# Fetching the picked heads' query and output bias rows with GpSimd, and a new order of steps on every engine

**Profile.** The page is one execution under the profiler, slowest core; times in us unless marked ns, Lnnn a source line. Parts: engine busy times, 40 slices in busy tenths (PEclk is TensorE's granted clock), DMA queues, the critical chain, the costliest instruction groups (busy, mean ns, idle before and its releaser), DMA issues.

```text
span 160.4 us, 2637 instructions; the slowest of 8 cores (159.1 to 160.4 us)
## 1 busy us (share of the span) xinstructions
PE 149.3 (93%) x884; PEld 122.6 (76%) x884; DVE 104.7 (65%) x326; ACT 64.4 (40%) x205; POOL 15.6 (10%) x28
## 2 busy tenths in 40 slices
PE   6989999999999988789999998999979999999991
PEld 6658899979978853457876786578858989998880
DVE  0073575126948596898779986778354585768994
ACT  3015133953555353895048003147136250482020
POOL 8120110001000010100110001000001051310000
PEclk9999999999999999999999999999999999999999
DMA  4999999999580599300000000111200011020001
GB/s 113 242 295 294 215 298 358 335 343 331 223 267 3 137 274 254 124 0 0 6 0 0 0 0 0 67 39 64 46 3 0 6 33 33 0 69 0 0 0 65
DMA packets 6436, 18.19 MB, mean 113 GB/s; under 512 B 772, under 2 KB 2968, under 8 KB 6040
## 3 DMA queue, kind: packets, MB, share of 16 engines
q1 hardware_dynamic: 5512, 16.73, 34.9%
q10 hardware_dynamic: 720, 0.79, 1.7%
q0 software_dynamic: 192, 0.52, 1.1%
HBM read 17.25 MB, written 0.79 MB: 112 GB/s over the span
## 4 chain that ended last, share of the span: by engine, by line
PE 77%; DMA 7%; ACT 6%; DVE 4%; issue 2%; ACTq 1%; DVEq 0%; SPq 0%; POOL 0%
PE psum L529 72%; DMA x_loaded<-in_x_in 4%; DMA room_late_tile<-rel_rows 2%; PE psum L554 2%; DMA rel_rows<-room_late_tile 2%; PE psum L689 1%; ACT room_late_tile L1048 1%; ACT room_probs_tile L978 1%; DVE probs_columns_tile L1293 1%; ACT room_late_tile L1011 1%; PE psum L788 1%; ACT probs_columns_tile L986 1%; ACT room_late_tile L1060 1%; PE psum L807 1%; ACTq L1074 1%
## 5 line engine op out<-in xcount | busy, mean ns | idle before, releaser
L529 PE MATMUL psum<-normed_columns_tile,w_slot 128*128 128x128 f32 x256 | 30.9, 276 | 0.0
L529 PEld LDWEIGHTS psum<-normed_columns_tile,w_slot 128*128 128x128 f32 x256 | 30.2, 192 | 0.8 <-issue 0.5
L529 PE MATMUL psum<-w_slot,hidden_columns_tile 128*128 128x256 f32 x128 | 29.7, 381 | 0.3 <-issue 0.2
L529 PEld LDWEIGHTS psum<-w_slot,hidden_columns_tile 128*128 128x128 f32 x128 | 23.4, 190 | 4.4 <-issue 1.7
L956 ACT ACTIVATE hidden_columns_tile<-psum,packed_weights 128x128 f32<-128x128 f32 x64 | 17.9, 378 | 12.7 <-PE psum L529 12.6
L500 POOL TENSOR_TENSOR rstd_tile<-rstd_tile,minus_half 128x1 f32<-128x1 f32 (+1 forms) x12 | 6.9, 577 | 98.5 <-DVE rstd_tile L1115 98.5
L1458 DVE SCALAR_TENSOR_TENSOR residual_rows_tile<-psum,gates_tile,residual_rows_tile 128x256 f32<-128x256 f32 x30 | 13.8, 481 | 2.5 <-PE psum L529 1.8
L529 PE MATMUL psum<-spline_weights,room_late_tile 128*128 128x256 f32 x64 | 14.4, 381 | 0.0
L529 PEld LDWEIGHTS psum<-spline_weights,room_late_tile 128*128 128x128 f32 x64 | 12.0, 190 | 2.2 <-issue 0.6
L529 PE MATMUL psum<-packed_weights,normed_columns_tile 128*128 128x512 f32 (+3 forms) x40 | 10.8, 398 | 0.1
L978 ACT ACTIVATE room_probs_tile<-psum,neg_max_tile 128x256 f32<-128x256 f32 x16 | 7.4, 470 | 5.8 <-DVE neg_max_tile L1286 5.8
(11 more groups left out here) (181 smaller groups left out, 224.2 us busy)
## 6 DMA issues: line engine op xcount, KB each, us to landing
w_slot<-in_units SPq DMA_DIRECT2D x16, 512.0 KB, 11.2
packed_weights<-in_packed SPq DMA_DIRECT2D x1, 2711.5 KB, 26.0
spline_weights<-in_spline_w SPq DMA_DIRECT2D x2, 1024.0 KB, 22.6
first_weights<-in_opening SPq DMA_DIRECT2D x6, 128.0 KB, 5.7
packed_weights<-in_packed SPq DMA_DIRECT2D x1, 512.0 KB, 8.7
rel_rows<-room_late_tile SPq DMA_DIRECT2D x2, 256.0 KB, 2.3
bias_rows<-in_rows SPq DMA_DIRECT2D x1, 328.5 KB, 8.2
ctx_columns<-in_ctx_t ACTq DMA_DIRECT2D x2, 128.0 KB, 3.7
```

The source lines that it names most:

```text
L529: return pe.matmul(o, a, b, start=start, stop=stop)
```

**Starting point.**

| | before |
|---|---|
| median of 3 runs | 164.01 us (162.33 to 180.93) |
| time of the profiled execution | 162.11 us |
| span of its slowest core | 160.4 us (cores: 159.1 to 160.4) |
| PE busy | 149.3 us, 93% |
| DVE busy | 104.7 us, 65% |
| ACT busy | 64.4 us, 40% |
| POOL busy | 15.6 us, 10% |
| chain that ended last | PE 77%, DMA 7%, ACT 6%, DVE 4% |

**Computes.**

```python
x = x + tanh(g_xattn[0]) * masked_attention(ln(x), ctx)          # block a
x = x + tanh(g_ffn[0]) * depth_gated_experts(ln(x))              # block b
x = x + tanh(g_xattn[1]) * kan(attention(ln(x), ctx))            # blocks c and kan
x = x + tanh(g_ffn[1]) * block_d(ln(x))                          # blocks d and f

def block_d(src):                                               
    src = src + _moa(_layer_norm(src, ln1_w, ln1_b), ...)
    return src + _moe_ffn(_layer_norm(src, ln2_w, ln2_b), ...)   # two of 16 experts

def _moa(x, gate_w, q_w, q_b, k_w, k_b, v_w, v_b, o_w, o_b, rel_table):
    gates = _topk_gates(x @ gate_w, KA)                          # 2 of 8 heads, softmax over the two
    q = (einsum('bsd,edh->bseh', x, q_w) + q_b) * HD ** (-0.5)
    k = x @ k_w + k_b
    v = x @ v_w + v_b
    scores = einsum('bqeh,bkh->beqk', q, k)
    rel_s = einsum('bqeh,rh->beqr', q, rel_table)
    rel_idx = clip(pos[None, :] - pos[:, None], -MAXP, MAXP) + MAXP
    scores = scores + take_along_axis(rel_s, rel_idx[None, None], axis=-1)
    p = softmax(scores, axis=-1)
    ctx = einsum('beqk,bkh->bqeh', p, v)
    out = einsum('bqeh,ehd,bqe->bqd', ctx, o_w, gates)
    return out + einsum('bqe,ed->bqd', gates, o_b)
```

**Patch.** The query biases are no longer added by a matmul with a transposed one-hot matrix. GpSimd fetches, for each row and each of its two picked heads, the row of `bias_q` from DRAM with an indirect transfer (`d_fetch:0`), and TensorE turns these rows and the picked queries into the same PSUM columns. The output biases are fetched in the same way (`d_fetch:1`), and VectorE adds them to the residual rows, weighted by the gates (`d_bias`). The steps `d_one_hot` of TensorE and ScalarE and `d_columns` of both are gone, as are the two tables of biases in SBUF and their loads. The lists of steps of TensorE, VectorE, ScalarE and GpSimd stand in a new order; the number of unread matmuls is the same. Of the lists, the part around block d is shown.

```diff
@@ -95,60 +95,60 @@
 
 ORDER = {
     "PE": """
...
-        kan_idle:0/0 kan_idle:0/1 kan_idle:1/0 d_turn/0 kan_base/1 d_values_gate/0 d_keys/0 d_query:0/0
-        d_query:1/0 kan_mm:0/1 kan_mm_lower:0/1 kan_mm:1/1 kan_mm_lower:1/1 d_one_hot/0 d_picked/0 kan_idle:1/1
-        d_turn/1 d_rel:0/0 d_rel:1/0 d_values_gate/1 d_query:0/1 d_keys/1 d_query:1/1 d_one_hot/1 d_scores/0
-        scores_idle:0/0 d_columns/0 d_picked/1 d_probs:0/0 d_probs:1/0 d_values:0/0 d_rel:0/1 d_rel:1/1
-        d_values:1/0 d_columns/1 d_scores/1 heads_idle:0/0 d_heads:0/0 d_heads:1/0 d_sum:0/0 d_sum:1/0 d_probs:0/1
-        scores_idle:0/1 d_probs:1/1 d_values:0/1 heads_idle:0/1 f_turn/0 d_values:1/1 f_gate/0 f_up:0/0
-        d_heads:0/1 f_up:1/0 d_heads:1/1 d_sum:0/1 d_sum:1/1 f_up:2/0 f_down:0/0 f_up:3/0 f_turn/1 f_down:1/0
...
+        kan_idle:0/1 kan_idle:1/1 d_turn/0 kan_base/1 d_values_gate/0 d_query:0/0 d_query:1/0 kan_mm:0/1
+        kan_mm_lower:0/1 kan_mm:1/1 kan_mm_lower:1/1 d_keys/0 d_picked/0 d_rel:0/0 d_turn/1 d_rel:1/0 d_values_gate/1
+        d_query:0/1 d_query:1/1 d_keys/1 scores_idle:0/0 d_scores/0 d_picked/1 d_probs:0/0 d_rel:0/1 d_probs:1/0
+        d_rel:1/1 d_values:0/0 d_values:1/0 heads_idle:0/0 d_scores/1 d_heads:0/0 scores_idle:0/1 d_heads:1/0
+        d_sum:0/0 d_sum:1/0 d_probs:0/1 d_probs:1/1 heads_idle:0/1 d_values:0/1 f_turn/0 d_values:1/1 f_gate/0
+        f_up:0/0 f_up:1/0 f_down:0/0 d_heads:0/1 d_heads:1/1 f_down:1/0 d_sum:0/1 d_sum:1/1 f_up:2/0 f_up:3/0
+        f_turn/1 f_down:2/0 f_down:3/0 f_gate/1 f_up:0/1 f_up:1/1 f_down:0/1 f_down:1/1 f_up:2/1 f_down:2/1
...
     """,
     "DVE": """
...
-        d_values_gate/0 d_best/0 kan_spline:0/1 kan_lower:0/1 kan_spline:1/1 kan_lower:1/1 d_one_hot/0 d_pick:0/0
-        d_pick:1/0 src_stats/1 moa_norm/1 d_turn/1 d_rel/0 d_values_gate/1 d_best/1 d_gates/0 d_one_hot/1
-        d_pick:0/1 d_pick:1/1 d_scores:0/0 d_scores:1/0 d_probs/0 d_factors/0 d_gates/1 d_rel/1 src_norm/0
-        d_spread:0/0 d_spread:1/0 d_heads/0 d_scores:0/1 d_scores:1/1 d_out/0 d_probs/1 ff_stats/0 ff_norm/0
-        d_factors/1 f_turn/0 d_spread:0/1 f_gate/0 d_spread:1/1 d_heads/1 f_best/0 f_base/0 f_spread/0 src_norm/1
-        d_out/1 ff_stats/1 ff_norm/1 f_down:0/0 f_turn/1 f_gate/1 f_best/1 f_spread/1 f_down:1/0 f_base/1
...
+        d_turn/0 kan_within:0/1 kan_within:1/1 src_norm/0 d_values_gate/0 kan_spline:0/1 d_best/0 d_one_hot/0
+        kan_lower:0/1 kan_spline:1/1 kan_lower:1/1 d_pick:0/0 d_pick:1/0 src_stats/1 moa_norm/1 d_turn/1 d_rel/0
+        d_gates/0 d_values_gate/1 d_best/1 d_one_hot/1 d_pick:0/1 d_pick:1/1 d_scores:0/0 d_scores:1/0 d_probs/0
+        d_factors/0 d_rel/1 d_gates/1 d_spread:0/0 d_spread:1/0 d_heads/0 d_scores:0/1 d_scores:1/1 d_bias/0 d_out/0
+        ff_stats/0 d_probs/1 ff_norm/0 f_turn/0 d_factors/1 f_gate/0 f_best/0 d_spread:0/1 d_spread:1/1 f_spread/0
+        d_heads/1 src_norm/1 d_bias/1 f_base/0 f_down:0/0 f_down:1/0 d_out/1 ff_stats/1 ff_norm/1 f_turn/1 f_down:2/0
...
     """,
     "ACT": """
...
-        kan_squares:1/1 d_keys/0 d_one_hot/0 d_picked/0 d_turn/1 d_gates/0 d_rel/0 d_keys/1 d_one_hot/1
-        d_columns/0 d_scores:0/0 d_scores:1/0 d_picked/1 d_probs/0 d_gates/1 d_spread:0/0 d_rel/1 d_spread:1/0
-        d_heads/0 d_scores:0/1 d_scores:1/1 d_columns/1 d_probs/1 f_turn/0 d_spread:0/1 d_spread:1/1 d_heads/1
-        f_spread/0 f_up:0/0 f_up:1/0 f_turn/1 f_spread/1 f_up:0/1 f_up:2/0 f_up:1/1 f_up:3/0 f_up:2/1 f_up:3/1
...
+        kan_silu/1 kan_distance:0/1 d_turn/0 kan_distance:1/1 kan_squares:0/1 kan_squares:1/1 d_gates/0 d_keys/0
+        d_picked/0 d_turn/1 d_rel/0 d_keys/1 d_scores:0/0 d_picked/1 d_scores:1/0 d_probs/0 d_gates/1 d_rel/1
+        d_spread:0/0 d_spread:1/0 d_heads/0 d_scores:0/1 d_scores:1/1 d_probs/1 f_turn/0 d_spread:0/1 d_spread:1/1
+        f_spread/0 f_up:0/0 f_up:1/0 d_heads/1 f_turn/1 f_spread/1 f_up:2/0 f_up:0/1 f_up:1/1 f_up:2/1 f_up:3/1
+        f_up:3/0
     """,
     "POOL": """
-        clear_keys zero_padding a_power/0 a_power/1 b_power/0 b_power/1 c_power/0 c_power/1 kan_power/0
-        kan_power/1 src_power/0 src_power/1 d_fill/0 d_fill/1 ff_power/0 f_fetch/0 ff_power/1 f_fetch/1
+        clear_keys zero_padding a_power/0 a_power/1 b_power/0 b_power/1 c_power/0 c_power/1 kan_power/0 kan_power/1
+        src_power/0 d_fetch:0/0 src_power/1 d_fill/0 d_fetch:0/1 d_fill/1 d_fetch:1/0 d_fetch:1/1 ff_power/0
+        f_fetch/0 ff_power/1 f_fetch/1
     """,
     "SP": """
         d_rel/0 d_shear/0 d_rel/1 d_shear/1 finish/1 finish/0
...
@@ -208,11 +208,9 @@
         W1 = [sb(f"w1_slot{k}", [P, W1_COLS]) for k in range(SLOTS)] * 2
         W2 = [sb(f"w2_slot{k}", [P, W2_COLS]) for k in range(SLOTS)] * 2
         ROW = sb("bias_rows", [P, NROWS])
-        NPAD = HD + 2 * 256 + T * (P + RANKS * P)
-        PAD = sb("zero_padded", [P, NPAD])
-        BQ, BE, BO = PAD[:, 0:HD], PAD[:, 128:384], PAD[:, 384:640]
-        gT = [PAD[:, 640 + t * P:640 + (t + 1) * P] for t in range(T)]
-        OHT = [PAD[:, 896 + t * 256:896 + (t + 1) * 256] for t in range(T)]
+        PAD = sb("zero_padded", [P, 256 + T * P])
+        BE = PAD[:, 0:256]
+        gT = [PAD[:, 256 + t * P:256 + (t + 1) * P] for t in range(T)]
         ident = sb("ident", [P, P])
         iota_f = sb("iota_f", [P, EF])
         iota_u = sb("iota_u", [P, EF], I32)
@@ -273,6 +271,7 @@
         HW = each("depth_weighted", [P, P])
         NM = each("mask_floor", [P, 256])
         LG = each("logits", [P, EF])
+        heads, query_rows = each("picked_heads", [P, RANKS], U32), each("picked_query_rows", [P, RANKS * HD])
         picks, picked_rows = each("picked_experts", [P, 2], U32), each("picked_bias_rows", [P, 2 * 256])
         top, topi, topf = each("top8", [P, 8]), each("top8_index", [P, 8], U32), each("top8_index_f", [P, 8])
         gw, gs = each("top_weights", [P, E0]), each("top_sum", [P, 1])
@@ -330,7 +329,7 @@
         keys_part, fold_part = sem("keys_part"), sem("fold_part")
         wv0_in, small_in, c_keys_in, wq_in, late_in = (
             sem(n) for n in ("wv0_in", "small_in", "c_keys_in", "wq_in", "late_in"))
-        rows_in, biases_in, spline_in = sem("rows_in"), sem("biases_in"), [sem(f"spline_in{g}") for g in range(KGROUPS)]
+        rows_in, spline_in = sem("rows_in"), [sem(f"spline_in{g}") for g in range(KGROUPS)]
         expert_bias_in = sem("expert_bias_in")
         w1_in = [sem(f"w1_in{u}") for u in range(UNITS)]
         w2_in = [sem(f"w2_in{u}") for u in range(UNITS)]
@@ -386,9 +385,8 @@
         d_top = signal("d_top", "DVE", "d_best")
         d_exp = signal("d_exp", "ACT", "d_gates")
         oh_ready, oh_gates = signal("oh_ready", "DVE", "d_one_hot"), signal("oh_gates", "DVE", "d_gates")
-        head_gates = signal("head_gates", "DVE", "d_gates")
-        oht_mm, oht_ready = signal("oht_mm", "PE", "d_one_hot"), signal("oht_ready", "ACT", "d_one_hot")
-        dgt_mm, dgt_ready = signal("dgt_mm", "PE", "d_columns"), signal("dgt_ready", "ACT", "d_columns")
+        heads_found, query_rows_fetched, head_rows_fetched = (
+            signal("heads_found", "DVE", "d_best"), per_tile("query_rows_fetched"), per_tile("head_rows_fetched"))
         qd_mm, picked = signal("qd_mm", "PE", "d_query"), signal("picked", "DVE", "d_pick")
         qs_mm, qs_ready = signal("qs_mm", "PE", "d_picked"), signal("qs_ready", "ACT", "d_picked")
         rel_mm = signal("rel_mm", "PE", "d_rel")
@@ -447,8 +445,6 @@
             for g in range(KGROUPS):
                 sp.dma_start(SW[:, g * KGROUP:(g + 1) * KGROUP].rearrange("p k l c o -> p (k l c o)"), spline_w[g]
                              ).then_inc(spline_in[g], 16)
-            sp.dma_start(BQ[0:EA, :], bias_q).then_inc(biases_in, 16)
-            sp.dma_start(BO[0:EA, :], bias_o).then_inc(biases_in, 16)
             load_packed("base", late_in)
             for u in range(E0, UNITS):
                 load_unit(u)
@@ -510,6 +506,14 @@
                 nc.gpsimd.tensor_copy(BS[t][:, :, beyond], RELR[t][:, :, edge:edge + 1].broadcast_to((P, RANKS, P))
                                       ).then_inc(rel_filled.sem, 1)
 
+            def d_fetch(t, k):
+                pool.wait_ge(*heads_found.at(t, 1))
+                table, rows, n, fetched = ((bias_q, query_rows, HD, query_rows_fetched), (bias_o, picked_rows, 256, head_rows_fetched))[k]
+                for r in range(RANKS):
+                    nc.gpsimd.indirect_dma_start(rows[t][:, r * n:(r + 1) * n], None, table,
+                                                 bass.IndirectOffsetOnAxis(ap=heads[t][:, r:r + 1], axis=0)
+                                                 ).then_inc(fetched[t], 16)
+
             def f_fetch(t):
                 pool.wait_ge(*index_ready.at(t, 1))
                 for r in range(2):
...
@@ -749,25 +753,13 @@
                 n = EH * HD
                 rows_of(PS[t][:, half, :], XT[t], q_w[:, :, half * n:(half + 1) * n]).then_inc(qd_mm.sem, 1)
 
-            def d_one_hot(t):
```

(91 more changed lines are left out.)

13 lines of the change are left out of this document (1 added, 12 removed).

**Estimate beforehand.** TensorE, busy 93% of the span, was taken to bound the kernel, though not where the change acts. Terms -0.3 - 0.2 - 0.6 + 0.5 - 0.7 = -1.3 us took 164.0 to about 162.7 us, range 160.4 to 165.0.

**Effect.** Change in run time: +0.72%.

The kernel became slower by 0.7%: 163.64 us median of 20 runs against 162.60 us of the kernel before on the same chips, a ratio of 1.0072 with a 95% interval of 1.0044 to 1.0101. The time lies inside the forecast range; the direction was not the one forecast. Ratios and mean spans leave out the few slow executions, in most of which the cores of one die ran at a lower clock; on the chip of the last two experiments cores 0 to 3 did so in nearly every execution, and there only cores 4 to 7 are compared.

A forecast was written before the change was run, and what follows sets the result against it.

The forecast's parts named there:

- one-hot and query-bias work: Block d, TensorE: one-hot transposes and bias matmuls removed, 1.2 us in all, of which 0.3 counted in TensorE's closed stretch.
- the output bias's matmul: TensorE's closed stretch: tile 1's output-bias matmul goes, counted as 0.2 us faster.
- ScalarE copies tile 1's relative scores sooner: Block d: ScalarE copies them before spreading tile 0's heads, which took 0.88 us of the chain; 0.6 us faster.
- VectorE's additions: Tile 0's two weighted output-bias additions, ahead of the second layer norm: about 0.9 us, partly covered, counted 0.5 us slower.
- the new order of the earlier blocks: Blocks ahead of block d: the rest of the new order may give some 0.7 us.
- the other four terms: One-hot and query-bias work -0.3, output bias's matmul -0.2, sooner copy of relative scores -0.6, VectorE's additions +0.5 us.
- A 256-column matmul was priced at 0.23 us: TensorE's bias work: sixteen such matmuls took 3.63 us, so one costs 0.23 and a 128-column one about half.
- VectorE's picks and the round trip through DRAM set the pace: Between 96 and 113 us these, not TensorE, were held to limit, so most of its removed work would not count.
- they land before the picks end: Block d: the fetches were to land 2.8 us after issue, before VectorE's picks end.
- the named way to the slower side: Tile 1's query biases, requested behind GpSimd's fill, land after the picks and delay the DRAM round trip; time near 166 us.

The follow-up runs named there:

- the last two experiments: The changed kernel with old early order and filling, without output biases: 159.18 us; the kernel before with only the late order new: 160.37 us (means, cores 4 to 7).

**Why the prediction was wrong.**

The prediction held that the fetches would take work off TensorE and that the new order would help as well: -0.3 us for one-hot and query-bias work, -0.2 for the output bias's matmul, -0.6 because ScalarE copies tile 1's relative scores sooner, +0.5 for VectorE's additions, -0.7 for the new order of the earlier blocks; in sum 1.3 us faster. Measured was 0.7% slower (1.0044 to 1.0101), about 1.2 us. That 163.64 us lies in the stated range of 160.4 to 165.0 is luck in part: the forecast started from 164.0 us, the median of three executions, and the kernel before measured 162.60 over twenty.

**The main cause: the order of the early blocks.** The kernel before, with nothing changed but the order of the steps ahead of block d, took 1.0065 of its time (1.0040 to 1.0090), its mean core 1.22 us longer. With those steps back in the old order and everything else of the change kept, the kernel took 1.0008 (0.9980 to 1.0035). Inside the new early order one stage, up to block b's first down matmul, grew by 0.94 us on every core, and it holds one new wait: ScalarE builds block c's keys, 3.80 us, ahead of the first hidden layer of block b, and TensorE stands for 0.8 us at 25 us in the trace. With the keys alone put back that stage was 4.09 us instead of 4.96, but the next one grew by 0.82: TensorE then waited for the next expert's weights (up to 0.6 us) or for the PSUM bank that the keys occupy (up to 0.8 us), on every core one or both. That kernel took 1.0036 (1.0015 to 1.0057), an interval that overlaps the changed kernel's. So the order as a whole is shown as the cause; that the keys are the main part of it rests on the trace, and a pair of unread matmuls of 0.87 us that the new order also moves was not tested alone.

**The step that failed** is the term "the rest of the new order may give some 0.7 us in the earlier blocks". It rested on no row. It had to be worked out by following a step that moved: the keys cost 3.80 us of ScalarE in any order, and in the new list the hidden layer, which TensorE needs next, comes behind them. The diff and the trace of before held all of that. With this term at +1.1 (0.65% of the time) instead of -0.7 and the others as forecast, the sum is 0.5 us slower. The rest of the 1.2 us is that the other four terms, in sum -0.6, did not come out on the slowest core: together they measured +0.1 us (1.0008; -0.3 to +0.6), though the mean core was 0.50 us shorter.

**TensorE's work: mis-sized, and on the path where it was held to be off it.** A 256-column matmul was priced at 0.23 us by a row of 16. The records count double: the six matmuls with the zero-padded tables show as 12 records, the two that are left as 4.

```profile
L529 PE MATMUL psum<-zero_padded x12: 379/379/455, 28.9 to 127.7; 128*128 128x256 f32 x12
```

```profile
L533 PE MATMUL psum<-zero_padded x4: 379/379/382, 32.2 to 48.2; 128*128 128x256 f32 x4
```

One matmul therefore costs 0.45 us (3.63 us for eight), and the work taken off is worth some 1.5 us in all instead of 1.2, an estimate from the same row. The prediction also held that between 96 and 113 us VectorE's picks and the round trip through DRAM set the pace. The chain of the kernel before goes through TensorE there until 106.66 us, but for ScalarE's 0.38 us copy of the one-hot columns:

```profile
96.94 1.98 PE psum L529 x10
...
99.39 5.21 PE psum L529 x20
...
104.81 1.73 PE psum L529 x8
```

So the work taken off counted for more than the 0.3 us forecast. From block d's columns to the end of tile 1's picks the kernel before took 22.58 us, the kernel with the new late order and the old bias matmuls 23.26 and the changed one 22.46, each the same within 0.05 us on all cores: the fetches gave 0.80 us there and the order had cost 0.68. The last stage, from the expert gate's matmul to the last addition, is where the output bias's matmul of tile 1 stood; it became shorter by 0.68 us (35.58 to 34.90 on the mean of the cores). With the late order alone it is 35.33, so 0.25 comes with the order and 0.43 with the matmul; 0.2 had been forecast.

**Late fetches: landing after the picks, but cheap.** The prediction said that they land before the picks end. On tile 1 the second transfer was issued at 105.00 us and landed 3.55 us later, the picks ended at 107.95, and TensorE waited 0.4 to 0.8 us on five of the eight cores. The forecast had used the 2.8 us of the expert biases' fetches. For comparison, the Trainium skill, "DMA: Bandwidth & Descriptors", section "Anatomy of one DMA — SWDGE (gpsimd) path", gives a transfer issued by GpSimd a fixed cost of some 2.0 us, mostly for its completion; the rows here show more, 2.8 before and 3.55 on this core. The price was small: with query biases loaded plainly at the start the mean core was 0.2 us shorter (158.88 against 159.06 us), and the time the same within the noise (1.0000 against 1.0008). This was also the named way to the slower side, and it is not what made the kernel slower.

**VectorE's additions: right in size, but they cost nothing that shows.** They take 1.00 us for tile 0, and the forecast counted half of it. Moving them ahead of tile 1's scores gave nothing (1.0028 against 1.0007, overlapping). With the output biases left out altogether, fetches and additions, the mean of four cores was 0.55 us below the kernel before, and with them 0.60 below, each on its own chip. The stage from tile 1's scores to the expert gate did grow, by 0.19 us in the changed kernel and by 0.49 with the early order put back, but it was no shorter without the additions (5.9 us on four cores, against 5.55).

**Tile 1's relative scores leave sooner, and it does not show on the slowest core.** With the late order alone they were written 3.61 us after the picks on seven of eight cores, before 4.23 to 4.60: that is the forecast 0.6 us or more. With the fetches as well it was 3.38 to 3.57 us on the cores where no transfer was late. With the early order put back the mean of the eight cores is 0.50 us shorter than before, and the slowest core 0.14 us longer, 160.65 against 160.51 us. The metric takes the slowest. One trace does not size this gain either, as the stage up to tile 1's scores holds the round trip through DRAM and scatters: 10.74 us before, 9.85 with only the early order changed, where its lists are the same. In the profiled execution of the kernel with the early order put back one of the cores in the rear waited 1.1 us for fetched rows and another 1.9 us because its relative scores of tile 0 took 3.9 us to DRAM instead of 2.0. So at least part of the gain is lost to transfers that are late on one core or another. What makes the spread stays open. Plain loads of the query biases left it as wide (1.55 us), and the late writes of tile 0's relative scores do not need the fetches: one core had 3.8 us in a kernel with the late order and no such fetch.

**What to carry to other kernels.**

A change that says "and the steps stand in a new order" is two changes; price the order too, by taking each long step that moved past another (here 3.80 us of ScalarE) and asking which engine needs the step it now stands in front of, and when. When one wait is taken away, look at what the engine would have waited for next: here weights in flight and a PSUM bank lay right behind it, and the next stage took back 0.82 of 0.87 us. On several cores count a gain only as far as the slowest core has it; a shorter path with transfers in it can make the mean shorter and the slowest no faster.

**What had not been expected of the hardware.**

- The granted clock fell to 0.81 on cores 4 and 5 in the 2 us behind TensorE's wait of 0.8 us, and stayed at 1.00 on the other six, which had the same wait. It cost those two cores about 0.5 us (49.28 us for the next stage against 48.79 to 48.84). With only the early order changed the same wait stood on all eight cores, and the clock stayed at 1.00 on each.
- The write of tile 0's 256 KB of relative scores to DRAM took 2.0 to 2.2 us on most cores, and 3.3 to 4.1 us on single ones: on 11 of 64 in the eight kernels with the new late order, among them one core of the kernel without any fetch for the heads (3.8 us), and on none of 16 in the two with the old late order (2.02 to 2.11). What delays it was not found.
- The second fetch of tile 1's query rows landed 2.5 to 4.0 us after its issue, from core to core of one kernel (2.62 to 3.84 us with the early order put back, on the four cores whose landings the trace has).
- An f32 matmul leaves two records in the trace and an f32 transpose one, so that "x16" of matmuls is eight (12 records for six matmuls, 2 for two transposes with the one-hot matrix).
